# Routing three batches of rows inside the fourth scan, and turning the first expert product round

### What is the reference?

```python
h = _L0_tok_ref(x, ...)                     # attention, 16 heads
h = jnp.concatenate([h, txt], axis=1)       # (4, 589, 256)
h = h + _L0_attn_ref(_layernorm(h), ...)    # scan over the 589 rows, 16 states
h = h + _L0_ffn_ref(_layernorm(h), ...)     # 14 experts

def _L0_ffn_ref(h, router_w, w1, b1, w2, b2):
    x = h.reshape(-1, 256)
    logits = x @ router_w                               # 14 experts
    assignments = jnp.argmax(logits, axis=-1)
    weights = softmax(logits)[assignments]              # the gate
    hid = gelu(x @ w1[e] + b1[e])                       # 256 -> 512
    out = hid @ w2[e] + b2[e]                           # 512 -> 256
    return out * weights
```

### Which lines change?

1. `back_ahead` takes the place of `back(3, 2)`: the fourth batch's attention goes ahead at eight units for five scan steps (16 units in the first 10 steps), its output projection, layer norm and the projections for its scan (`turn_tokens`, `project_x`, `project_dt`, in the banks 0 to 2) follow beside the last steps of the third scan; `front(None, 3)` is gone. The third batch's `add_y` moves into step 0 of the fourth scan.
2. The layer norm of the expert layer is computed batch by batch. Within the fourth scan the first 15 row tiles are normalised, turned and given logits (pairs of tiles, `route_turn`, `route_logits`), the choice is made at step 10, the places at step 12, and their 15 scatters are issued. Behind the scan only the fourth batch's 5 tiles go this way; their rows fill up the last tile of each expert and then open further tiles at the end of the list.
3. The choice is made for all tiles at once by maxima and comparisons, in place of `max` and `max_index` for each tile.
4. `up` holds blocks of W1 stationary and streams the turned rows (16 records of 128 columns a tile for 4 of 512), so its result is already turned: `hidden` and the DVE copy ahead of it are gone. W1 is loaded for each of the 32 tiles (512 KB) into 4 places once the tiles' experts are known; W2 stays whole.

```diff
-            for b in range(NB):
-                nxt = b + 1 if b + 1 < NB else None
-                front(nxt, b)
-                back(nxt, b)
+            for b in range(NB - 2):
+                front(b + 1, b)
+                back(b + 1, b)
+            front(NB - 1, NB - 2)
+            back_ahead(NB - 1, NB - 2)
+            back(None, NB - 1)
             one_expert()
...
+            def back_ahead(eb, cb):                      # PE
+                for n in range(NS):
+                    for u in units_ahead(n):
+                        tscores(eb, u)
+                        if u:
+                            weighted(eb, u - 1)
...
+                    if n == 14:
+                        turn_tokens(eb, low)
+                    if n >= 2:
+                        add_state(cb, n - 2)
...
+                project_x(eb, low)
+                add_state(cb, NS - 2)
+                project_dt(eb, low)
+                add_state(cb, NS - 1)
+                turn_y(cb)
+                skip(eb)
...
+            def back_ahead(eb, cb):                      # DVE
...
+                    if n == 10:
+                        values(eb)
+                    if n == 12:
+                        residual(eb)
+                        moments(eb)
+                output_gate(cb, NS - 1)
+                step_size(eb)
+                input_size(eb)
...
                         recurrence(cb, n)
+                        if n == 0 and eb is None:
+                            add_y(cb - 1)
+                            route_variances(cb - 1)
+                        if n == 2 and eb is None:
+                            route_scales(cb - 1)
                         if n:
                             output_gate(cb, n - 1)
+                        if n == 10 and eb is None:
+                            route_choice(0)
+                        if n == 12 and eb is None:
+                            route_places()
...
-            for t in range(G):
-                nc.gpsimd.indirect_dma_start(xs_dram, ..., xa[:, t, :], ...)
+            for part, tiles in enumerate((range(NF), range(NF, G))):
+                pool.wait_ge(act_xa, len(PAIRS) if part else NPF)
+                pool.wait_ge(dve_slots, part + 1)
+                for t in tiles:
+                    nc.gpsimd.indirect_dma_start(xs_dram, ..., xa[:, t, :], ...)
...
                 q.dma_start(xg[:, v, :], xs_dram[bass.ds(j * P, P), :]).then_inc(tile_in[v], 16)
+                e = q.value_load(tei[0:1, bass.ds(j, 1)], min_val=0, max_val=NE1 - 1)
+                if not first:
+                    q.wait_ge(pe_up, j - XB + 1)
+                q.dma_start(W1[:, v:v + 1, :, :], A["w1"][:, bass.ds(e, 1)]).then_inc(tile_in[v], 16)
...
-                    for c in range(KC):
-                        m = nc.tensor.matmul(ps[:, 2 + u, :], xgT[:, u, c, :], W1[:, e, c, :], start=(c == 0), stop=(c == KC - 1))
...
-                    for f in range(FC):
-                        m = nc.tensor.transpose(ps[:, 4 + u, P * f:P * (f + 1)], hid[:, u, P * f:P * (f + 1)], ident[:, :])
-                    m.then_inc(pe_hidT, 1)
+                    for f in range(FC):
+                        for c in range(KC):
+                            m = nc.tensor.matmul(ps[:, 2 + u, P * f:P * (f + 1)], W1[:, v, c, P * f:P * (f + 1)], xgT[:, u, c, :],
+                                                 start=(c == 0), stop=(c == KC - 1))
+                    m.then_inc(pe_up, 1)
```

More of the change, by code:

```diff
@@ L42, in fusion_kernel @@
     XB = 4
+    NF = NT * (NB - 1)
+    PAIRS = [(t, min(t + 2, NF)) for t in range(0, NF, 2)] + [(t, min(t + 2, NB * NT)) for t in range(NF, NB * NT, 2)]
+    NPF = (NF + 1) // 2
     ctx = ExitStack()
@@ L156, in fusion_kernel @@
         toff = lb("toff", [P, NE1])
+        tend128 = lb("tend128", [P, NE1])
+        sofar = lb("sofar", [P, NE1])
+        base3 = lb("base3", [P, NE1])
+        total = lb("total", [P, NE1])
+        more = lb("more", [P, NE1])
+        tend3 = lb("tend3", [P, NE1])
+        jump = lb("jump", [P, NE1])
         pos = lb("pos", [P, G, NE1])
+        beyond = lb("beyond", [P, NT, NE1])
         slotf = lb("slotf", [P, G])
@@ new lines, in route_turn, with route_logits @@
+            def route_turn(p):
+                pe.wait_ge(act_xa, p + 1)
+                if p >= 2:
+                    pe.wait_ge(act_xaT, p - 1)
+                for t in range(*PAIRS[p]):
+                    for c in range(KC):
+                        at = D * (t - PAIRS[p][0]) + P * c
+                        m = nc.tensor.transpose(ps[:, p % 2, at:at + P], xa[:, t, P * c:P * (c + 1)], ident[:, :])
+                m.then_inc(pe_xaT, 1)
+            def route_logits(p):
+                if p == 0:
+                    pe.wait_ge(late_in, 16 * N_LATE)
+                pe.wait_ge(act_xaT, p + 1)
+                for t in range(*PAIRS[p]):
+                    for c in range(KC):
+                        m = nc.tensor.matmul(ps[:, 2, NE1 * t:NE1 * (t + 1)], xaT[:, p % 2, t - PAIRS[p][0], c, :], rw[:, c, :],
+                                             start=(c == 0), stop=(c == KC - 1))
+                m.then_inc(pe_lg, 1)
@@ new lines, in route_rank @@
+            def route_rank(part):
+                tiles = slice(NF, G) if part else slice(0, NF)
+                width = NE1 * (tiles.stop - tiles.start)
+                pe.wait_ge(dve_hot, part + 1)
+                if part:
+                    pe.wait_ge(dve_slots, 1)
+                chosen = hot[:, tiles, :].rearrange("p g e -> p (g e)")
+                nc.tensor.matmul(ps[:, 3, 0:width], tri[:, :], chosen, start=True, stop=True)
+                nc.tensor.matmul(ps[:, 4, 0:width], onesm[:, :], chosen, start=True, stop=True).then_inc(pe_rank, 1)
@@ L790, in one_expert @@
+            def one_expert():
+                for p in range(NPF, len(PAIRS)):
+                    route_turn(p)
+                    if p > NPF:
+                        route_logits(p - 1)
+                route_logits(len(PAIRS) - 1)
+                route_rank(1)
                 pe.wait_ge(dve_te, 1)
-                pe.wait_ge(w_in, 16 * NE1)
+                pe.wait_ge(w_in, 8 * NE1 + 16)
                 def turn(j, v, first):
-                    pe.wait_ge(tile_in[v], XB * (j - v) + 16)
+                    pe.wait_ge(tile_in[v], 2 * XB * (j - v) + 32)
@@ L803, in expert, with up @@
                     return pe.value_load(tei[0:1, bass.ds(j, 1)], min_val=0, max_val=NE1 - 1)
-                def up(j, u, first):
-                    e = expert(j)
+                def up(j, v, first):
+                    u = v % 2
                     pe.wait_ge(act_xg, j + 1)
-                    if not first:
-                        pe.wait_ge(dve_hid, j - 1)
-                    for c in range(KC):
-                        m = nc.tensor.matmul(ps[:, 2 + u, :], xgT[:, u, c, :], W1[:, e, c, :], start=(c == 0), stop=(c == KC - 1))
-                    m.then_inc(pe_up, 1)
-                def hidden(j, u, first):
-                    pe.wait_ge(dve_hid, j + 1)
                     if not first:
@@ L831, in step @@
                 def step(j, v, first, left=2):
-                    hidden(j, v % 2, first and v < 2)
                     if left > 0:
-                        up(j + 1, (v + 1) % 2, first and v < 1)
+                        up(j + 1, (v + 1) % XB, first and v < 1)
                     if left > 1:
@@ L1160, in back @@
                     take_y(cb)
-            def normalise_rows():
-                def rows(g, first):
-                    if not first:
-                        act.wait_ge(pe_xaT, 2 * g)
-                        act.wait_ge(dve_xa, g)
-                    for m in range(TG):
-                        ins = nc.scalar.activation(xab[:, m, :], Hs[:, TG * g + m, :], ACT.Identity, bias=lbias[:, bass.ds(TG * g + m, 1)],
-                                                   scale=lrstd[:, bass.ds(TG * g + m, 1)])
-                    ins.then_inc(act_xab, 1)
-                def turned(g, first):
-                    if not first:
-                        act.wait_ge(pe_lg, g)
-                    for h in range(TG // 2):
-                        act.wait_ge(pe_xaT, 2 * g + h + 1)
-                        nc.scalar.activation(xaT[:, 2 * h:2 * h + 2, :, :].rearrange("p m c t -> p (m c t)"), ps[:, h, :], ACT.Copy).then_inc(act_xaT, 1)
-                act.wait_ge(ln_stats, 1)
-                nc.scalar.activation(lrstd[:, :], lrstd[:, :], ACT.Ln).then_inc(ln_std, 1)
-                act.wait_ge(ln_std, 1)
-                nc.scalar.activation(lrstd[:, :], lrstd[:, :], ACT.Exp, scale=-0.5).then_inc(ln_std, 1)
-                act.wait_ge(ln_done, 1)
-                rows(0, True)
-                turned(0, True)
-                with act.Fori(1, GG) as g:
-                    rows(g, False)
-                    turned(g, False)
@@ L1190, in one_expert @@
-            def one_expert():
-                act.wait_ge(late_in, 16 * N_LATE)
```

(149 more changed lines are left out.)

288 lines of the change are left out of this document (139 added, 149 removed).

### Where does the old version spend its time?

How to read it: one execution, slowest core, us unless ns; L and a number is a source line. 1 busy time by engine, 2 the same in 40 slices (tenths; PEclk the granted TensorE clock), 3 DMA queues, 4 the chain that set the end, 5 groups by cost and what they waited for, 6 DMA issues and landing times. The chain is left out here.

```text
span 1299.9 us, 14300 instructions
## 1 busy us (share of the span) xinstructions
PE 993.6 (76%) x4596; PEld 514.1 (40%) x4597; DVE 784.1 (60%) x1379; ACT 444.6 (34%) x809; POOL 163.7 (13%) x200
## 2 busy tenths in 40 slices
PE   6999888888888898886556633999719989637990
PEld 2333332343323433334222532666516657423440
DVE  3620579976899768994699340222245676872325
ACT  1046227632366333662322411333312332212220
POOL 1000000000000000000000023222200011254761
PEclk9789899998999999998578656999959999868995
DMA  3089212302023010330232662211064000208977
GB/s 94 1 265 307 98 72 76 129 20 74 19 93 131 1 77 1 112 112 1 107 119 75 261 284 72 62 47 57 26 243 190 1 14 9 78 8 292 399 261 238
DMA packets 70458, 147.13 MB, mean 113 GB/s; under 512 B 10794, under 2 KB 55037, under 8 KB 66432
## 3 DMA queue, kind: packets, MB, share of 16 engines
q1 hardware_dynamic: 62912, 138.67, 30.2%
q0 software_dynamic: 7488, 7.70, 1.9%
HBM read 115.45 MB, written 43.69 MB: 122 GB/s over the span
## 5 line engine op out<-in xcount | busy, mean ns | idle before, releaser
L688 PE MATMUL ps<-hC,ident 128*128 128x512 f32 (+1 forms) x384 | 158.9, 555 | 73.4 <-DVE hC L1473 73.4
L1414 DVE TENSOR_REDUCE mxn<-ps 128x2 f32<-128x1024 f32 x128 | 151.4, 1221 | 70.0 <-PE ps L578 69.2
L1465 DVE TENSOR_TENSOR_SCAN hst<-dA,dBu 128x1180 f32<-128x1180 f32 x64 | 167.0, 2609 | 0.5
L1106 ACT ACTIVATE Ph<-ps 128x1024 f32<-128x1024 f32 x128 | 124.1, 1022 | 98.7 <-PE ps L666 98.7
L688 PEld LDWEIGHTS ps<-hC,ident 128*128 128x128 f32 x384 | 73.9, 206 | 185.2 <-DVE hC L1473 115.1
L578 PE MATMUL ps<-Kh,Qh 32*128 32x512 f32 x512 | 110.9, 692 | 16.2 <-DVE mxn L1414 13.8
L666 PE MATMUL ps<-Qh,Kh 32*128 32x512 f32 x512 | 89.9, 663 | 5.3 <-ACT Ph L1106 4.9
L1357 POOL COPY xa<-home 128x20 f32<-128x20 f32 x1 | 0.2, 217 | 723.2 <-DMA home<-in_home 723.2
L1456 DVE TENSOR_TENSOR dBu<-dtu,bc 128x1180 f32<-128x1180 f32 x64 | 87.9, 1379 | 0.9 <-DMA bc<-bc_dram 0.9
L1473 DVE TENSOR_TENSOR hC<-hst,bc 128x1180 f32<-128x1180 f32 x64 | 86.9, 1362 | 0.0
L556 PE MATMUL ps<-xT,wqk 128*128 128x512 f32 x128 | 70.3, 682 | 6.5 <-DMA wqk<-in_wqk 5.6
(11 more groups left out here) (243 smaller groups left out, 1398.7 us busy)
## 6 DMA issues: line engine op xcount, KB each, us to landing
bc<-bc_dram SPq DMA_DIRECT2D x64, 590.0 KB, 3.7
ring<-in_we SPq DMA_DIRECT2D x16, 2048.0 KB, 15.4
W<-in_w SPq DMA_DIRECT2D x14, 1024.0 KB, 17.4
xs_dram<-zeros SPq DMA_DIRECT2D x1, 8224.0 KB, 42.7
xg<-xs_dram SPq DMA_DIRECT2D x16, 514.0 KB, 11.3
yg<-ys_dram SPq DMA_DIRECT2D x12, 640.0 KB, 7.9
ys_dram<-zeros SPq DMA_DIRECT2D x1, 5120.0 KB, 47.2
xs_dram<-zeros SPq DMA_DIRECT2D x1, 4112.0 KB, 18.2
```

The lines of the kernel that those rows point to most:

```text
L688: m = nc.tensor.matmul(tail[:, lo:hi], ident[:, :], state[:, lo:hi], start=False, stop=(n == NS - 1), skip_group_check=True)
L1106: nc.scalar.activation(Ph[:, n % 2, 2 * g:2 * g + 2, :], ps[:, 2 * g:2 * g + 2, :], ACT.Exp, scale=float(HD) ** -0.5).then_inc(act_p, 1)
L1414: nc.vector.tensor_reduce(slots32(mxn[:, hg % 2, i, :])[:, 2 * g:2 * g + 2, HD], ps[:, 2 * g:2 * g + 2, :], AX.X, ALU.max, negate=True).th ...
L1465: nc.vector.tensor_tensor_scan(hst[:, k % 2, :, :].rearrange("p c t -> p (c t)"), dA[:, k % 2, :, :].rearrange("p c t -> p (c t)"), dBu[:, ...
```

### How long did it take before?

| | |
|---|---|
| median of three runs | 1298.13 us (1293.06, 1302.53, 1298.13) |
| the profiled execution: its own time, its span | 1302.06 us, 1299.9 us |
| busy in the span: PE, PEld, DVE, ACT, POOL | 993.6, 514.1, 784.1, 444.6, 163.7 us |
| mean granted clock | 0.879 of full speed |
| 600 to 650 us: PE, DVE busy, clock | 24.66, 27.25 us, 0.62 |
| 750 to 800 us: PE, DVE, POOL busy, clock | 9.63, 13.40, 19.61 us, 0.50 |
| 850 to 900 us: PE, DVE, POOL busy, clock | 50.00, 14.48, 14.09 us, 1.00 |

### What did the forecast say?

Three stretches bound the change: the hand-over's PE-ACT-DVE chain, routing and scattering behind the fourth scan, and the PE-bound expert loop. Savings of 3 + 42 + 12 = 57 us off 1298 gave 1241 us, between 1224 and 1262.

### Faster or slower?

The kernel now needs 4.0% less time.

The changed kernel takes 1245.70 us (median; 1240.85 to 1254.12) against 1297.81 us before (1293.06 to 1302.53, both from ten runs). The ratio is 0.960, with a 95% interval of 0.957 to 0.963: 52 us faster. The profiled execution took 1249.55 us with a span of 1247.3, so the two spans differ by 52.6.

What follows compares the result with a forecast made beforehand.

Steps and rivals of the forecast that it cites:

- Routing: Between the fourth scan and the expert loop: fewer scatters and less routing work left behind the scan, net 42 us faster.
- 19 us less for scatters: Behind the fourth scan: 5 scatters stay for 20, one every 1.28 us, so 19 us less.
- 27 less for logits, choice, places and constants: Wait ahead of the scatters: 5 tiles instead of 20, smaller place arithmetic, constants loaded earlier; about 27 us off.
- 3 more for the first W1 block: Ahead of the first expert tile: the first W1 block, fetched only now, gives back about 3 us.
- Expert loop: On PE: four transposes of 0.43 us a tile go, up stays near 1.75 us; 32 tiles save about 12 us.
- Hand-over: Third to fourth scan: 40 us without scanning shrink to about 12, less costs inside both scans; net about 3 us faster.
- 28 us less waiting: Between third and fourth scan: projections beside the last steps leave about 12 of 40 us, so 28 go.
- 6 moved into the third scan: Third scan: DVE takes about 6 us of the fourth batch's values, residual and moments there.
- 12 into the fourth: Fourth scan: DVE takes about 12 us of routing and add_y inside it.
- 5 to 10 for PE: Third scan: 1.6 attention units a step make PE the slower engine for ten steps, costing 5 to 10 us.
- The way in which the forecast would have ended slower: Expert loop paced by W1 fetches (38 us more), both scans stalled (25 more): about 1316 us; over 1% slower given 0.02.

### Why was the prediction right, and where it was off?

The main cause of the 52 us: the routing of the first 15 row tiles left the path between the fourth scan and the expert loop. From the scan's end to the first turned tile 84.1 us passed before and 40.9 after (-43.2), while the fourth scan, which now holds that work, grew by 12.1 us. With all routing put back behind the scan the kernel took 1272.2 us, 26.5 more than the changed one; with only the scatters put back 1263.2 us, 17.5 more. Of the fourth scan's growth 7.9 us are that routing. The turned first product is the second cause (11.6 us when undone), and the fourth attention ahead the third (8.5 us when undone).

- Routing. The forecast was 19 us less for scatters, 27 less for logits, choice, places and constants, and 3 more for the first W1 block. Its terms add up to 43, and it carried 42. Measured in the two traces: 19.3 less for scatters, 28.6 less from the scan's end to the first of the late scatters (55.0 to 26.4), 4.8 more from the last scatter to the first tile (4.65 to 9.42), so 43.2. With 15 scatters moved back behind the scan, 1.28 us apart, the first tile came 17.6 us later after the scan. The 3 us for W1 were two things. The block itself holds the first tile for 2.8 us (SP's first row load to the first tile: 5.1 us with the fetch, 2.3 before). The other 2.0 are rows that land later: from the start of the last scatter to the first row load that waits for it 4.3 us pass, against 2.4 before. In between, 9 MB of W2 and b2, issued from 725.6 us on, move at mostly over 400 GB/s until about 750; with all 20 scatters moved behind those loads it was 2.35 us again. The Trainium skill ("DMA: Bandwidth & Descriptors", section "Queues, rings and completion order") says that each DMA engine takes its queues in turn, packet by packet; the runs agree so far as more in the other queue made the rows later: with 2 MB more ahead of them it was 6.5 us.
- Expert loop. The forecast was that 16 records of 128 columns with their own weight loads take nearly as long as four of 512, so that the transposes' 0.43 us a tile go almost whole: 12 us. Measured 4.10 to 3.73 us a tile, which is 11.8 us for 32 tiles; with the first product put back alone the kernel took 1257.3 us, 11.6 more. The loop as a whole is 13.8 us shorter in the traces; the other 2.0 lie at its two ends. A record takes (774.40 - 772.62) / 16 = 0.111 us, so the first product takes 1.78 us a tile for 1.72. The Trainium skill ("TensorE: Matmul & The Clock Gate", section "LDWEIGHTS (loading the stationary operand)") puts a weight load at its columns divided by 1.2 in ns, by which an estimate for 128 columns is 107 ns. The trace agrees with it so far as a load of 128 columns with every record left them 0.111 us apart, close to a quarter of the 0.43 us of a 512-column record, so the loads add next to nothing to the streams.
- Hand-over, from the third scan's last output gate to the fourth scan's first drive. The forecast was 28 us less waiting against 6 moved into the third scan, 12 into the fourth, and 5 to 10 for PE. Measured 28.6 less, 15.5 more in the third scan (8.5 of it DVE waiting for PE while the attention ran ahead, at two units in some steps) and 12.1 more in the fourth. The net, forecast at 3, was 1.0. Of that the attention ahead is worth 8.5 us (with it taken back alone the kernel took 1254.2 us), and the routing inside the scan gives 7.9 back.
- The total. 57 us were forecast and 52 came. In the two traces the stretches that the forecast treated did give 57.2 (1.0, 43.2 and 13.8, less 0.8 behind the loop). What it put at nothing is the stretch ahead of the third scan. From the second scan's first drive to the third's 157.0 us passed before and 163.0 after, and 160.6 to 163.2 in the six other kernels, whose code there is that of the changed one. New in it is the expert layer's norm computed batch by batch: six short DVE instructions stand ahead of the maxima for which PE waits, and PE's wait is 2.09 us in place of 1.31. Over the 20 us from 100 to 120 us behind the second scan's first drive the granted clock was then 0.67 against 0.84, and 0.67 to 0.75 in the six others. Ahead of the second scan the same instructions lengthen the same wait as much, but there the clock was 0.83 in both traces and the distance between the scans' first drives stayed (157.5 before, 157.6 after). So the longer stretch is seen in all seven traces of the new code against one of the old, and fits what is missing from the medians; that the moved norm causes it through the clock is not shown, as no run moves it back.
- Profiles and medians. From the start to the second scan's first drive the seven traces of the new code take anywhere from 346.0 to 355.2 us, with the same instructions, and the executions profiled lie from 2.5 us under (346.0) to 5.7 above (355.2) the median of their kernel. The profile of before was itself 4.3 us above its median (1302.06 for 1297.81). From the third scan on, stretches of the same code agree within about 1 us from trace to trace. So stretches can be compared between single profiles, but not their spans.
- What stays open. With the attention ahead, the routing inside the scan and the turned product all taken back, the kernel took 1296.2 us, the time of before. Yet its first tile came 78.2 us after the fourth scan, 5.9 sooner than before the change: the last scatter started 9.0 us sooner, and from there to the first tile 3.1 more passed (7.8 for 4.7), W1's block being fetched there. Against it stand 3.6 us more between the second and the third scan. Which of the earlier constants, the choice by comparisons and the pairs of tiles gives the 9.0 us no run tells.
- The way in which the forecast would have ended slower did not come about: W1's fetches (3.8 us from issue to landing, issued up to three tiles ahead) never paced the loop, whose PE was busy for 50.00 of 50 us from 800 to 850.

### What carries over to other kernels?

Look for the stretch between two stages where every engine waits for a serial chain, and ask what of the chain's input is known before the earlier stage ends: here three quarters of the rows were, and moving their part into a scan gave 26.5 of 52 us. Work moved into a busy stage must be booked there too: the acceleration took 28 us out of the hand-over (39.0 to 11.4) and cost 19 in the scans beside it (15.5 and 3.7). A few short instructions put ahead of something that PE waits for have to be booked as well: the stretch that got six of them came out 3.6 to 6.3 us longer, though no run shows that they are the whole of it. An expert's weights fetched tile by tile were free here although a fetch takes as long as a tile (3.8 and 3.7 us), since the fetches were issued tiles ahead and the DMA engines, busy for 0.63 of the time in the loop, kept up. The first fetch was not free (2.8 us), and issuing it earlier gained nothing while the DMA engines were full.

### What did the runs show of the hardware that was not expected?

- A scatter's landing depends on what else is in the DMA engines. From the last scatter's start to the first load that waits for it: 2.4 us with no other large load in them, 4.3 with W2 and b2 in them, 6.5 with four W1 blocks more.
- Some indirect DMAs that GpSimd issues beside a running scan take it longer. On the POOL timeline of the changed kernel:

```profile
708.75 1.00 POOL L1432 DMA_INDIRECT xs_dram<-xa,slots  x1 [0.30 <-issue]
710.06 2.15 POOL L1432 DMA_INDIRECT xs_dram<-xa,slots  x1 [0.30 <-issue]
712.52 1.04 POOL L1432 DMA_INDIRECT xs_dram<-xa,slots  x1 [0.30 <-issue]
713.86 2.38 POOL L1432 DMA_INDIRECT xs_dram<-xa,slots  x1 [0.30 <-issue]
```

  Three of the 15 took 1.99 to 2.38 us for the usual 0.97, all while the scan ran; with all 20 scatters behind the scan none took over 1.14. What in the scan holds them is not shown. It cost nothing, as the last of the 15 was issued at 725.6, 19 us before the next was due.
- Two executions of the same instructions, with PE equally busy, can run at different clocks. The same stretch, from 120 to 130 us behind the second scan's first drive, in two kernels that do not differ until the fourth scan, by engine (clock, DMA share and GB/s at the end). With all routing behind the fourth scan, and then with only the scatters behind it:

```profile
466.00:476.00 10.00, 10.00 (x41) 3.72 (x40) 5.38 (x5) 2.03 (x3) 0.00 (x0) 1.00 0.47 147
```

```profile
466.77:476.77 10.00, 10.00 (x32) 3.72 (x30) 5.08 (x5) 1.35 (x2) 0.00 (x0) 0.83 0.28 86
```

  PE counts as busy for as long in both, but finished 41 records in one and 32 in the other. The projection at its start (eight records) took 2.82 us in the first and 4.21 in the second. Why the clock rose sooner in one is open.
